# Three 16 bit parts in place of 32 bit rows for a segment sum in a two-layer graph network

## What was changed

The normalized row x of layer 1 is also kept as three bfloat16 numbers: high = bf16(x), middle = bf16(x - high), low = x - high - middle. ScalarE makes high and middle, VectorE the two differences, in phase c0, chunk by chunk, and a third store writes them to HBM as rows of 3 x 256 bfloat16 (1536 bytes, beside the 1024 byte rows of `xn1`, which are still stored). The second pass gathers those rows, builds its one-hots in bfloat16, and makes three products a tile, all added in the same bank of PSUM. The eight ring slots of the second pass lie in memory that is used otherwise before; their columns of ones are set once. The first pass is as before.

```diff
...
 RING = 8
+SLOT = (3 * D + 2) // 2
 assert 0 < LAST <= P and NC % 2 == 1 and NS % RING == 0
...
 C0_ACT = (named(0, "h0") + named(1, "hT") + named(0, "h1") + named(1, "a0") + named(0, "h2") + named(1, "a1")
-          + named(0, "h3", "h4", "h5") + named(1, "zT") + named(0, "h6", "h7"))
+          + named(0, "h3", "h4") + named(-1, "high") + named(0, "h5") + named(1, "zT") + named(-1, "middle")
+          + named(0, "h6", "h7"))
 C0_DVE = (named(1, "h") + named(-1, "x2", "nstats", "nmean", *["n" + x for x in RSQRT], "xn", "pstats", "pmean", "ptake")
-          + named(1, "x1", "stats", "mean", *RSQRT, "z", "logit", "max", "arg", "argf", "one", "oneT", "mask"))
+          + named(1, "x1", "stats", "mean", *RSQRT, "z") + named(-1, "remains")
+          + named(1, "logit", "max", "arg", "argf", "one", "oneT", "mask") + named(-1, "low"))
 C1_PE = named(2, "hT", "gnn") + named(0, "rank") + named(1, "zT", "rh", "logit")
...
         xn0_d, r_d, x2_d, xn1_d, q0_d = (dram(n, [N, D]) for n in ("xn0", "r", "x2", "xn1", "q0"))
+        parts_d = dram("parts", [N, 3 * D], BF16)
         zs_d = dram("zs", [NEXP1 * CAP, D])
...
         row_of = sb("row_of", [128, NS])
-        gblk = sb("gblk", [1, 2, NG], I32)
+        gblk = sb("gblk", [128, 2, NG], I32)
         order = sb("order", [1, NT], I32)
-        rest = sb("rest", [128, 320])
+        rest_all = sb("rest", [128, SLOT])
+        rest = rest_all[:, 0:320]
+        onehot_of = work["TM"][:, :, :].rearrange("p s n -> p (s n)")[:, 0:RING * T // 2].bitcast(BF16)\
+            .rearrange("p (u n) -> p u n", n=T)
+        slot_words = [rows[:, :, :].rearrange("p u n -> p (u n)")[:, SLOT * u:SLOT * (u + 1)] for u in range(5)] + [
+            work["TM"][:, 1, 0:SLOT], gblk[:, 0, 0:SLOT].bitcast(F32), rest_all[:, :]]
+        SLOTS = [x.bitcast(BF16) for x in slot_words]
+        assert len(SLOTS) == RING
         ident = sb("ident", [128, 128])
...
         assert 7 * EC <= 8192
+        PARTS = [free_all[0:T, 8192 + 3 * EC + 3 * D * s:8192 + 3 * EC + 3 * D * (s + 1)].bitcast(BF16)
+                 .rearrange("p (t n) -> p t n", t=2) for s in range(2)]
+        REMAINS = free_all[0:T, 8192 + 3 * EC + 6 * D:8192 + 3 * EC + 8 * D].rearrange("p (t n) -> p t n", t=2)
         keyf, blk, is_b, scan, rank, start, lane, tmp = (state_all[:, n * EC:(n + 1) * EC] for n in range(8))
...
         norm_step = sem("norm_step")
-        xn0_loaded, r_loaded, x2_stored, xn1_stored = ([sem(f"{n}_{s}") for s in range(2)] for n in
-                                                       ("xn0_loaded", "r_loaded", "x2_stored", "xn1_stored"))
+        xn0_loaded, r_loaded, x2_stored, xn1_stored, parts_stored = (
+            [sem(f"{n}_{s}") for s in range(2)]
+            for n in ("xn0_loaded", "r_loaded", "x2_stored", "xn1_stored", "parts_stored"))
+        ones_set = sem("ones_set")
         def moved(sems, j):
...
                 load_r(j)
-            for j in range(-1, NC + 1):
-                if j >= 1:
+            for j in range(-1, NC + 2):
+                if j >= 2:
+                    wait(sp, c0_dve.done("low", j - 2))
+                    store_c0(j - 2, parts_d, PARTS, parts_stored)
+                if 1 <= j <= NC:
                     wait(sp, c0_dve.done("x2", j - 1))
...
                         wait(sp, moved(xn1_stored, j - 1))
+                        wait(sp, c0_dve.done("remains", j - 1))
                     load_xn0(j + 3)
...
                 nc.gpsimd.indirect_dma_start(
-                    out=rows[:, t % RING, 0:D], out_offset=None, in_=table,
+                    out=SLOTS[t % RING][:, 0:3 * D] if e else rows[:, t % RING, 0:D], out_offset=None, in_=table,
                     in_offset=bass.IndirectOffsetOnAxis(
...
                     pool.wait_ge(rested, n)
-                nc.gpsimd.memset(rest[:], 0.0).then_inc(rested, 1)
+                nc.gpsimd.memset(rest, 0.0).then_inc(rested, 1)
             for c in range(EC):
...
             wait(pool, c0_pe.end())
+            for j in (NC - 2, NC - 1):
+                wait(pool, moved(parts_stored, j))
             nc.gpsimd.memset(SUM[1][:, :, D:D + 1], 0.0).then_inc(sums_zeroed, 1)
-            for j in (NC - 2, NC - 1):
-                wait(pool, moved(xn1_stored, j))
+            pool.wait_ge(rested, PACED + EC)
             pool.wait_ge(srec_taken, 8)
             hold(pool)
+            for x in SLOTS:
+                nc.gpsimd.memset(x[:, 3 * D:3 * D + 1], 1.0).then_inc(ones_set, 1)
+            pool.wait_ge(ones_set, RING)
             for t in range(NS):
-                gather(1, xn1_d, t)
+                gather(1, parts_d, t)
             for j in range(NP):
...
                 relu_up(4)
+                q = j - 1
+                if 0 <= q < NC:
+                    wait(act, c0_dve.done("xn", q))
+                    if q >= 2:
+                        wait(act, moved(parts_stored, q - 2))
+                    move(PARTS[q % 2][:, :, 2 * D:3 * D], ZT[q % 2]).then_inc(*c0_act.add("high", q))
                 relu_up(5)
                 turned("zT", FT)
+                if 0 <= q < NC:
+                    wait(act, c0_dve.done("remains", q))
+                    move(PARTS[q % 2][:, :, D:2 * D], REMAINS).then_inc(*c0_act.add("middle", q))
                 relu_up(6)
...
                 lanes = srec[:, bass.ds(turn * RING, RING), 0:1].to_broadcast([128, RING, T])
-                nc.vector.tensor_tensor(onehot, iota_t[:].rearrange("p (u n) -> p u n", u=1).to_broadcast([128, RING, T]),
+                nc.vector.tensor_tensor(onehot_of, iota_t[:].rearrange("p (u n) -> p u n", u=1).to_broadcast([128, RING, T]),
                                         lanes, ALU.is_equal).then_inc(onehot_made, RING)
...
                     ins.then_inc(*c0_dve.add("z", c))
+                if ends:
+                    wait(dve, c0_act.done("high", q))
+                    if q:
+                        wait(dve, c0_dve.done("low", q - 1))
+                    nc.vector.tensor_tensor(REMAINS, ZT[s], PARTS[s][:, :, 2 * D:3 * D], ALU.subtract)\
+                        .then_inc(*c0_dve.add("remains", q))
                 units(5)
...
                 units(8)
+                if ends:
+                    wait(dve, c0_act.done("middle", q))
+                    nc.vector.tensor_tensor(PARTS[s][:, :, 0:D], REMAINS, PARTS[s][:, :, D:2 * D], ALU.subtract)\
+                        .then_inc(*c0_dve.add("low", q))
             take_records(0)
...
                         pe.wait_ge(group_added, turn * GROUPS + (e * NG + u // 2 + 1))
-                    nc.tensor.matmul(PSUMS[u // 2 % 2][0:T, 0:D + 1], onehot[:, u, :], rows[:, u, :],
-                                     start=(u % 2 == 0), stop=(u % 2 == 1)).then_inc(row_free, 1)
+                    acc = PSUMS[u // 2 % 2]
+                    nc.tensor.matmul(acc[0:T, 0:D + 1], onehot_of[:, u, :], SLOTS[u][:, 2 * D:3 * D + 1],
+                                     start=(u % 2 == 0), stop=False, skip_group_check=True)
+                    nc.tensor.matmul(acc[0:T, 0:D], onehot_of[:, u, :], SLOTS[u][:, D:2 * D],
+                                     start=False, stop=False, skip_group_check=True)
+                    nc.tensor.matmul(acc[0:T, 0:D], onehot_of[:, u, :], SLOTS[u][:, 0:D],
+                                     start=False, stop=(u % 2 == 1), skip_group_check=True).then_inc(row_free, 1)
             def sum_groups_between(phase, k, g0, g1):
...
```

More of the change, by code:

```diff
@@ L1613, in sort_blocks @@
                 dve.wait_ge(sort_sums, 3 * e + 3)
-                step(nc.vector.tensor_scalar(gblk[:, e, :], TILE_OF, -1.0, None, ALU.mult))
+                step(nc.vector.tensor_scalar(gblk[0:1, e, :], TILE_OF, -1.0, None, ALU.mult))
                 if e == 0:
```

## The computation

```python
xn = _layernorm(x)                                   # layer 0
x = x + gnn0(xn, edge_weight) + mix0(xn)
x = x + ffn0(_layernorm(x))
xn = _layernorm(x)                                   # layer 1
agg = xn.at[dst].add(xn[src])                        # the second pass of sums
x = x + (deg_isqrt[:, None] * agg) @ L1_gnn_weight + mix1(xn)   # mix1: 4 attention layers
x = x + ffn1(_layernorm(x))
```

## The kernel as it stood

| what | value |
|---|---|
| median of 3 runs | 6377.27 us (6375.66 to 6382.31) |
| profiled execution | 6376.4 us, span 6374.7 us |
| TensorE matmul busy | 5239.3 us, 82% |
| TensorE weight load busy | 4398.3 us, 69% |
| VectorE busy | 3405.6 us, 53% |
| ScalarE busy | 1357.2 us, 21% |
| GpSimd busy | 4114.0 us, 65% |
| DMA | 477.79 MB, mean 75 GB/s |
| mean granted TensorE clock | 0.927 of full speed |

### Profiler output for the unedited kernel

The page is one execution under the profiler, slowest core; times in us unless marked ns, Lnnn a source line. Parts: engine busy times, 40 slices in busy tenths (PEclk is TensorE's granted clock), DMA queues, the critical chain, the costliest instruction groups (busy, mean ns, idle before and its releaser), DMA issues.

```text
span 6374.7 us, 86312 instructions
## 1 busy us (share of the span) xinstructions
PE 5239.3 (82%) x24677; PEld 4398.3 (69%) x24677; DVE 3405.6 (53%) x9807; ACT 1357.2 (21%) x3062; POOL 4114.0 (65%) x4969
## 2 busy tenths in 40 slices
PE   0066777059999999989999999999999999977894
PEld 0055666037777777768888788878887788865782
DVE  8887666135555555547445644555455554447223
ACT  0021222001111111114223422331112311111340
POOL 6988888775555555588888885036763267646106
PEclk9987888579999999999999999999999999987895
DMA  1032222043333333621001100323332234362324
GB/s 42 6 91 87 64 68 55 3 116 98 100 97 101 98 101 99 94 45 49 20 17 29 47 17 22 73 88 100 102 101 79 76 109 118 110 87 73 96 92 131
DMA packets 319695, 477.79 MB, mean 75 GB/s; under 512 B 98912, under 2 KB 239958, under 8 KB 319374
## 3 DMA queue, kind: packets, MB, share of 16 engines
q0 software_dynamic: 153136, 262.81, 16.6%
q1 hardware_dynamic: 166238, 211.17, 10.9%
HBM read 371.27 MB, written 102.33 MB: 74 GB/s over the span
## 4 chain that ended last, share of the span: by engine, by line
PE 65%; POOL 15%; DMA 7%; DVE 7%; issue 5%; ACT 1%; DVEq 1%; SPq 0%; POOLq 0%; ACTq 0%
PE bank L2474 17%; PE bank L2485 14%; POOL scratch_sorted L1036 10%; PE bank L2715 5%; PE bank L2540 5%; PE bank L2697 5%; PE bank L2520 5%; DMA scratch_sorted<-sb_FREE 4%; PE bank L2979 3%; POOL sb_rest L1053 3%; PE bank L2840 3%; PE bank L2465 2%; DMA sb_rows<-scratch_xn,sb_row_of 2%; PE bank L3021 1%; PE bank L2692 1%
## 5 line engine op out<-in xcount | busy, mean ns | idle before, releaser
L1043 POOL DMA_INDIRECT sb_rows<-scratch_xn,sb_row_of x1760 | 1722.0, 978 | 1418.5 <-PE bank L2520 453.9
L1036 POOL DMA_INDIRECT scratch_sorted<-sb_FREE x1564 | 1603.1, 1025 | 353.8 <-issue 276.0
L2485 PE MATMUL bank<-sb_work_FT,sb_W 128*128 128x250 f32 x4400 | 1009.2, 381 | 144.3 <-ACT sb_work_QF L1123 127.3
L2485 PEld LDWEIGHTS bank<-sb_work_FT,sb_W 128*128 128x128 f32 x4400 | 845.8, 193 | 257.9 <-ACT sb_work_QF L1123 130.5
L1123 ACT ACTIVATE sb_HT<-bank,sb_cols 128x250 f32<-128x250 f32 x1333 | 553.7, 467 | 1952.9 <-PE bank L2697 1057.8
L2474 PE MATMUL bank<-sb_W,sb_HT 128*125 128x256 f32 x4000 | 893.5, 380 | 0.7 <-ACT sb_HT L1123 0.7
L2474 PEld LDWEIGHTS bank<-sb_W,sb_HT 128*125 128x125 f32 x4000 | 752.3, 188 | 115.2 <-ACT sb_HT L1123 1.1
L2540 PE MATMUL bank<-sb_rows,sb_work_TM 128*125 128x257 f32 x1760 | 471.5, 391 | 212.9 <-DMA sb_rows<-scratch_xn,sb_row_of 210.8
L1053 POOL MEMSET sb_rest<- 128x320 f32 x1402 | 547.9, 391 | 1.0
L2540 PEld LDWEIGHTS bank<-sb_rows,sb_work_TM 128*125 128x125 f32 x1760 | 329.4, 191 | 285.6 <-issue 195.0
L1907 DVE TENSOR_TENSOR sb_STATE<-sb_STATE,bank 125x257 f32 x440 | 185.6, 422 | 620.6 <-PE bank L2540 590.1
(11 more groups left out here) (399 smaller groups left out, 6929.4 us busy)
## 6 DMA issues: line engine op xcount, KB each, us to landing
sb_rows<-scratch_xn,sb_row_of POOLq DMA_INDIRECT x1760, 2.8
scratch_sorted<-sb_FREE POOLq DMA_INDIRECT x1564
scratch_qT<-sb_work_QF SPq DMA_DIRECT2D x100, 250.0 KB
sb_work_QF<-scratch_qT SPq DMA_DIRECT2D x100, 250.0 KB
sb_work_XC<-in_x SPq DMA_DIRECT2D x50, 250.0 KB
sb_W<-in_L_mix_W SPq DMA_DIRECT2D x9, 1024.0 KB
sb_work_XC<-scratch_zs SPq DMA_DIRECT2D x28, 256.0 KB, 2.7
scratch_ys<-sb_work_KT SPq DMA_DIRECT2D x28, 256.0 KB, 2.0
```

The lines of the kernel that those rows point to most:

```text
L1036: nc.gpsimd.indirect_dma_start(out=sorted_d[e], out_offset=bass.IndirectOffsetOnAxis(ap=pos[e][0:n, c:c + 1], axis=0), in_=rec[e][0:n, 2 * ...
L1043: nc.gpsimd.indirect_dma_start(out=rows[:, t % RING, 0:D], out_offset=None, in_=table, in_offset=bass.IndirectOffsetOnAxis(ap=row_of[:, t: ...
L2485: ins = nc.tensor.matmul(dst[:, b, :], w[:, k0 + k, 128 * (b0 + b):128 * (b0 + b) + 128], source[:, k, :], start=(n == 0), stop=(n == 2 * ...
```

## Forecast, written ahead of the run

The prediction took TensorE to bound both changed stretches: 93 us less for products, 23 us more for gathers and 7 us more for the split gave -63 us, so 6314 us, range 6275 to 6350.

## On the chip

About level: a run takes 0.44% less time than it did.

The kernel after takes 6352.62 us (median of 8 runs, 6347.38 to 6357.54) against 6378.04 us before in the same runs: ratio 0.9956, 95% interval 0.9945 to 0.9967. The medians differ by 25 us, where 63 were forecast, and the time lies 2.6 us above the range.

What follows compares the result with a forecast made beforehand.

Steps and rivals of the forecast that it cites:

- TensorE bounds both stretches: First-layer normalization and second pass of sums: TensorE busy 488 of 500 us and 149.75 of 150 us.
- the 93 us due: Second pass: 880 tiles, each 106 ns shorter, make 93 us less if the three weight loads stay hidden.
- A pass costs 106 ns: Second-pass products: one pass over the columns takes 106 ns, and a tile goes from four passes to three.
- The sum: Whole kernel: -93 us for products, +23 for gathers, +7 for the split, together -63 us.
- The term for gathers: Second pass, both attention layers: larger rows and a shorter pair add 20 to 25 us of waits.
- just keeping up: Second pass: GpSimd needs 38 us for a pair's 32 gathers, while a pair would last 42.6 us.
- The split: First-layer normalization, 25 chunks: two passes each on VectorE and ScalarE cost 5 to 10 us in in-order stalls.
- The price of a larger row on GpSimd: Second-pass gathers: 1.5 times as long per row makes pairs 57 us against 46, kernel about 6660 us; slower 0.08.

## Afterwards

### Why the forecast had the direction and missed the size

**TensorE bounds both stretches, so the whole saving shows: wrong at the change from one pair of chunks to the next, in the last attention layer, and around the pairs.** The main cause of the outcome is that taking out one of four passes over the columns gave the second pass of sums 30.9 us of the 93 us due, because TensorE then met waits that shorter products do not shorten: for VectorE's additions in the third attention layer (15.8 us of the gain missing), for gathered rows in the fourth (24.8 us missing), and in the stretches before, between and behind these pairs (21.7 us missing). With half of the gathers left out and two of VectorE's additions per pair done earlier, a pair took 42.3 to 42.6 us instead of the 46.0 to 46.1 before, the full 3.4 us due.

**A pass costs 106 ns, three instead of four, weight loads hidden: right.** In the trace after, products of a tile start 0.11 us apart, three in 0.33 us, where a tile took 0.435 us before. The Trainium skill, page "TensorE: Matmul & The Clock Gate", section "Back-to-back issue gap", gives the gap of an isolated warm product as N / 2.4 + 2.5 ns and says that in a stream of loads and products this under-counts at small N and over-counts at large N. An estimate by that formula for 256 columns is 109 ns; the stream here ran at 110 ns.

**First miss: a wait for additions on VectorE, 16 us, not in the sum.** The sum had no term for VectorE in the second pass. At the change of pairs in the third layer VectorE makes residual additions, statistics and copies before the two sums that free the banks. In the timeline after:

```profile
4539.41 1.28 DVE L2229 TENSOR_TENSOR sb_STATE<-sb_STATE,bank 125x512 f32 x2
...
4541.81 1.40 DVE L2247 BATCH_NORM_STATS2 sb_STAT<-sb_STATE 125x6 f32 x4
...
4543.56 0.41 DVE L2257 COPY sb_MVA<-sb_MV 125x4 f32 x2
...
4545.30 0.42 DVE L1875 TENSOR_TENSOR sb_FREE<-sb_FREE,bank 125x257 f32 x1 [1.34 <-issue]
4545.78 0.32 PE L2564 MATMUL bank<-sb_rows,sb_work_TM 128*125 128x257 bf16 x1 [1.37 <-DVE sb_FREE L1875]
```

and the same place before:

```profile
4543.31 1.28 DVE L2186 TENSOR_TENSOR sb_STATE<-sb_STATE,bank 125x512 f32 x2
...
4549.28 0.42 DVE L1842 TENSOR_TENSOR sb_FREE<-sb_FREE,bank 125x257 f32 x1 [1.38 <-issue]
4549.76 2.15 PE L2520 MATMUL bank<-sb_rows,sb_work_TM 128*125 128x257 f32 x8 [0.21 <-DVE sb_FREE L1842]
```

VectorE's chain from the residual additions to the first sum is as long as before (5.9 us after, 6.0 before), but TensorE's work beside it has become shorter: it lost 0.2 us here before and loses 1.4 us now, and over the layer these waits grew from 1.9 to 14.9 us. The 11 pairs of the third layer gained 21.5 us of the 37.3 due. With the two additions put ahead of the statistics they gained 36.0, and the kernel took 6330.3 us, ratio 0.9918 to before.

**The term for gathers, 20 to 25 us over both layers for larger rows and shorter pairs: the size came out for the pairs of the fourth layer, in part by luck.** Ten pairs there gained 9.1 us of the 33.9 due, and TensorE's waits for gathered rows in them grew from 2.1 to 19.9 us. With rows of 1024 bytes again they gained 11.6 us more, so the size of the rows is about half of it; with half of the gathers they reached the full due. GpSimd "just keeping up" was not the limit: in the third layer, with the additions moved, pairs of 42.7 us got every row in time. What differs in the fourth layer are the loads of x2, the stored values that its last residual adds. With them reduced to one partition, and the additions moved, ten pairs took 431.5 us instead of 446.7, and the waits for rows in them fell from 20.0 to 7.1 us. The Trainium skill, page "DMA: Bandwidth & Descriptors", section "Queues, rings and completion order", says that each DMA engine goes round the queues it has work for, a packet at a time; these 15 us are in line with it, but no run here shows the turn-taking itself.

**Second miss: the 208 tiles outside these pairs, 22 us, counted as gained.** The sum took 106 ns for every one of the 880 tiles. These 208 gained 0.3 us. In the last stretch of the pass TensorE waited for gathers already in the kernel before; its chain of waits shows landings of over 11 us there,

```profile
5654.14 11.68 DMA sb_rows<-scratch_xn,sb_row_of
```

and shorter products buy nothing where a gather lands last. From SyncE's last load of queries to the last product it took 88.3 us before, 90.9 after, 62.6 with half of the gathers, and 74.6 with the gathers of the last 46 tiles, which hold padding only, spread over other rows. The stretch between the two layers' pairs took 363.2 us before, 359.9 after and 342.3 with half of the gathers. The granted clock of these stretches was lower after the change, 0.92 to 0.89 at the end of the pass and 0.96 to 0.95 between the layers. The hundredths lost times the lengths make an estimate of some 6 us of the 22; no run parts this from the waits.

**The split: 5 to 10 us; not contradicted, and not shown.** The first pass of sums beside it went from 1409.9 to 1412.6 us between its first and last product, and the second pass started 7.0 us later than before. Six other kernels that make this split started it 4.0 us sooner to 10.6 us later than the kernel before, so its share is not known more closely.

**The price of a larger row on GpSimd, feared as the way to a slower kernel: none.** The gather instruction took 946 ns at the median for 1536 bytes and for 1024, and the mean over the second pass went from 1005 to 1017 ns, not to 1.5 times as much.

The sum as measured: 93.2 us due, less 15.8 in the third layer's pairs, 24.8 in the fourth's, 21.7 for the other tiles, and 9.3 before and after the pass, leaves 21.6 us, as in the profiled executions (6374.7 to 6353.1).

### What to carry to other kernels

When an engine is 99% busy in a stretch, the price of its work is worth its full amount only until the next wait becomes the last one; look at every place where the engine already waits a few tenths of a microsecond, and count the work in stretches that wait for something else as worth nothing. A sum of pieces times saving should be made stretch by stretch: steady pairs, changes of pairs, and the ends of the pass. On an in-order engine, put the short operation that frees another engine's buffer ahead of long ones that nobody waits for.

### What the runs showed of the hardware

- Gathers whose 128 lanes all name one row are slow. The last 46 tiles of the second pass are padding of this kind. In windows of 68 and 80 us that hold them, GpSimd's queue held the DMA engines 381 ns for a packet of 3.1 KB, against 181 ns with rows spread over the table, and the end of the pass took 90.9 us against 74.6.
- GpSimd's time for an indirect gather of 128 rows hardly depended on their size (medians of 946 ns at 1024 and at 1536 bytes; means of 1005 and 1017 ns in the second pass).
- A 16 bit product of 256 columns with new weights each time ran at one per 0.11 us at full granted clock, with the 0.14 us weight loads overlapped.
